# First attention: gate additions on TensorE for one step in four instead of half of every second step

## The edit

Steps with s mod 4 = 1 now have both additions on TensorE (+G with an identity, -G with its negative) and one exp of 1024 columns straight from PSUM; the other three have both on VectorE. The two maps of a step lie in one two-bank tile. The scores of step s+2 go into the banks of step s: after a TensorE step they wait for its exp, and stand behind the background work in the order, just before y of s. `ROOM_A` gives VectorE's background the steps in which it adds nothing.

```diff
-ROOM_A = (0.5, -0.5, 1.1, 0.1, 0.5, 0.1, 1.1, 0.1)
+ROOM_A = (1.4, -0.5, 0.2, 0.2, 1.4, 0.1, 0.2, 0.2)
...
-    pL = [ps(f"pL{i}", p2) for i in range(4)]
+    pL = [p2.enter_context(nc.psum_tensor(f"pL{i}", [128, 2, QT], F32)) for i in range(2)]
...
     def on_pe(s):
-        return s % 2 == 1
+        return s % 4 == 1
...
         def step_l(s):
             if s >= 2:
-                pe.wait_ge(s_s, s - 1)
-                if on_pe(s):
-                    pe.wait_ge(s_p, (s - 2) // 2 + 1)
+                if on_pe(s - 2):
+                    pe.wait_ge(s_e, s - 1)
+                else:
+                    pe.wait_ge(s_s, s - 1 - pe_gates(s - 2))
...
         def step_a(s):
             pe.wait_ge(s_g, s + 1)
-            pe.matmul(pL[2 * (s % 2) + 1][:, :], nident[:, :], Gt[s % G_RING][:, :], start=False,
-                      stop=True, skip_group_check=True).then_inc(s_a, 1)
+            for sg, sign in enumerate((pident, nident)):
+                m = pe.matmul(pL[s % 2][:, sg, :], sign[:, :], Gt[s % G_RING][:, :], start=False,
+                              stop=True, skip_group_check=True)
+            m.then_inc(s_a, 1)
...
+            held = 0 <= s + 2 < NSA and on_pe(s)
...
-            if 0 <= s + 2 < NSA:
+            if 0 <= s + 2 < NSA and not held:
                 step_l(s + 2)
...
                 for label in work.get(("a", s), ()):
                     background(label)
+            if held:
+                step_l(s + 2)
...
-            m = ve.tensor_tensor(sx[:, 0, :], pL[2 * (s % 2)][:, :], gt[:, :], OP.add)
-            if not on_pe(s):
-                m = ve.tensor_tensor(sx[:, 1, :], pL[2 * (s % 2) + 1][:, :], gt[:, :], OP.subtract)
-            m.then_inc(s_s, 1)
+            ve.tensor_tensor(sx[:, 0, :], pL[s % 2][:, 0, :], gt[:, :], OP.add)
+            ve.tensor_tensor(sx[:, 1, :], pL[s % 2][:, 1, :], gt[:, :], OP.subtract).then_inc(s_s, 1)
...
-            if 0 <= s + 1 < NSA:
+            if 0 <= s + 1 < NSA and not on_pe(s + 1):
                 step_s(s + 1)
...
             if on_pe(s):
-                ac.wait_ge(s_a, s // 2 + 1)
-                ac.activation(e[:, 1, :, :], pL[2 * (s % 2) + 1][:, :], AF.Exp).then_inc(s_p, 1)
-                ac.wait_ge(s_s, s + 1)
-                ac.activation(e[:, 0, :, :], Sx[s % S_RING][:, 0, :], AF.Exp).then_inc(s_e, 1)
+                ac.wait_ge(s_a, pe_gates(s + 1))
+                ac.activation(e[:, :, :, :], pL[s % 2][:, :, :], AF.Exp).then_inc(s_e, 1)
```

More of the change, by code:

```diff
@@ L517, in build_program @@
     nident = sb("nident", (128, 128), BF16)
+    pident = sb("pident", (128, 128), BF16)
     Qn2 = sb("Qn", (128, 4, 128), BF16)
@@ L644, in on_pe, with pe_gates @@
     def on_pe(s):
-        return s % 2 == 1
+        return s % 4 == 1
+    def pe_gates(s):
+        return (s + 2) // 4
     def q_lo(t, j):
@@ L669, in build_program @@
     nid_v, z_po, wo_v, rows_v = (sem(n) for n in ("nid_v", "z_po", "wo_v", "rows_v"))
-    qn, s_d, s_g, s_l, s_s, s_a, s_p, s_e, s_y = (
-        sem(n) for n in ("qn", "s_d", "s_g", "s_l", "s_s", "s_a", "s_p", "s_e", "s_y"))
+    qn, s_d, s_g, s_l, s_s, s_a, s_e, s_y = (
+        sem(n) for n in ("qn", "s_d", "s_g", "s_l", "s_s", "s_a", "s_e", "s_y"))
     yev, zz_po, rms_v, yt_po = (sem(n) for n in ("yev", "zz_po", "rms_v", "yt_po"))
@@ L825, in step_l @@
                 js, cs = slice(128 * j, 128 * (j + 1)), slice(QA * jj, QA * (jj + 1))
[L826 to L830, removed]
+                for sg in range(2):
+                    rows = slice(64 * sg, 64 * (sg + 1))
+                    m = pe.matmul(pL[s % 2][:, sg, cs], K[rows, h, js], Q[rows, h, qsl],
+                                  start=jj == 0 or not on_pe(s), stop=not on_pe(s),
+                                  tile_position=(64 * sg, 0), skip_group_check=on_pe(s))
             m.then_inc(s_l, 1)
@@ L1248, in vector_program @@
         ve.wait_ge(d_nid, 16)
+        mark(ve.tensor_copy(pident[:, :], nident[:, :]))
+        ve.wait_ge(v_own, own[0])
         ve.tensor_scalar(nident[:, :], nident[:, :], -1.0, None, OP.mult).then_inc(nid_v, 1)
@@ L1395, in scalar_program @@
                 if r >= G_RING:
-                    ac.wait_ge(s_s, r - G_RING + 1)
                     if on_pe(r - G_RING):
-                        ac.wait_ge(s_a, (r - G_RING) // 2 + 1)
+                        ac.wait_ge(s_a, pe_gates(r - G_RING + 1))
+                    else:
+                        ac.wait_ge(s_s, r - G_RING + 1 - pe_gates(r - G_RING + 1))
                 ac.activation(Gt[r % G_RING][:, :], pD[:, :], AF.Tanh).then_inc(s_g, 1)
@@ L1405, in scalar_program @@
             if on_pe(s):
-                ac.wait_ge(s_a, s // 2 + 1)
-                ac.activation(e[:, 1, :, :], pL[2 * (s % 2) + 1][:, :], AF.Exp).then_inc(s_p, 1)
-                ac.wait_ge(s_s, s + 1)
-                ac.activation(e[:, 0, :, :], Sx[s % S_RING][:, 0, :], AF.Exp).then_inc(s_e, 1)
+                ac.wait_ge(s_a, pe_gates(s + 1))
+                ac.activation(e[:, :, :, :], pL[s % 2][:, :, :], AF.Exp).then_inc(s_e, 1)
             else:
-                ac.wait_ge(s_s, s + 1)
+                ac.wait_ge(s_s, s + 1 - pe_gates(s + 1))
                 ac.activation(e[:, :, :, :], Sx[s % S_RING][:, :, :], AF.Exp).then_inc(s_e, 1)
@@ L1559, in gpsimd_program @@
                 po.wait_ge(s_y, NSA)
-                po.wait_ge(s_s, NSA)
+                po.wait_ge(s_s, NSA - pe_gates(NSA))
                 po.wait_ge(s_e, NSA)
```

## What the kernel has to compute

```python
L1 = einsum('bhnd,bhmd->bhnm', l2norm(q1), l2norm(k1)) * cos_scale     # 8 heads, two score maps each
L2 = einsum('bhnd,bhmd->bhnm', l2norm(q2), l2norm(k2)) * cos_scale
G  = tanh(delta_gain * (L1 - L2))
A1 = softmax(L1 + G)                 # the gate is added to one map
A2 = softmax(L2 - G)                 # and subtracted from the other
y  = (A1 - lambda_full * A2) @ v     # then RMS norm, output projection, residual
...                                  # FFN, causal attention with RoPE, FFN again
```

## Where the time went without the edit

| what | value |
|---|---|
| measured time, median of 3 runs | 1592.57 us (1592.4 to 1593.28) |
| profiled execution, its own time | 1592.44 us; span of its slowest core 1590.9 us |
| steady stretch of the first attention, 530 to 630 us: PE, DVE, ACT busy | 95.41, 81.27, 98.43 us of 100 |
| steps in 430 to 1030 us | 388 tanh in 600 us, 1.546 us a step |
| ACT idle in that stretch | 10.6 us of 600 before its four kinds of instruction |
| one set of four score matmuls (L826, L828) | 700.47 to 700.86 us |
| granted TensorE clock, 430 to 1030 us | 1.00 |

### Profiler output for the unedited kernel

One profiled execution on the slowest core, in us unless ns is written; L12 is line 12 of the kernel. 1 busy time (PEld: TensorE's weight loads), 2 busy tenths in 40 slices (PEclk: granted clock), 3 DMA queues, 4 the chain that ended last, 5 costly groups with the idle time before them and its releaser, 6 DMA issues.

```text
span 1590.9 us, 44212 instructions; the slowest of 8 cores (1578.1 to 1590.9 us)
## 1 busy us (share of the span) xinstructions
PE 1462.1 (92%) x13087; PEld 759.6 (48%) x13312; DVE 1056.0 (66%) x1944; ACT 1217.3 (77%) x1872; POOL 615.1 (39%) x1020
## 2 busy tenths in 40 slices
PE   2899988889999999999999999999899999999998
PEld 1344434545555555555555555544334344444443
DVE  3474558878888888887878888764664644434355
ACT  1674749989999999999999999921256777888830
POOL 3010003435666566565665656663420312000000
PEclk9999999999999999999999999999999999999999
DMA  9714104210121111211101211175221243222225
GB/s 191 133 54 107 54 3 96 102 60 14 27 61 21 54 33 27 62 20 54 34 27 61 47 53 34 27 124 81 70 47 28 51 76 85 60 91 59 90 74 146
DMA packets 135064, 100.88 MB, mean 63 GB/s; under 512 B 101923, under 2 KB 120483, under 8 KB 134838
## 3 DMA queue, kind: packets, MB, share of 16 engines
q1 hardware_dynamic: 118518, 83.16, 19.9%
q0 software_dynamic: 16320, 14.88, 6.7%
HBM read 67.79 MB, written 17.83 MB: 54 GB/s over the span
## 4 chain that ended last, share of the span: by engine, by line
PE 66%; ACT 10%; issue 9%; DVE 9%; DMA 4%; SPq 1%; POOL 1%; DVEq 0%; ACTq 0%; another core or an unknown queue 0%; POOLq 0%
PE pY L860 11%; PE pqk L729 8%; PE pL L826 7%; PE pYb L988 5%; PE pS L964 5%; PE pD L847 5%; ACT E L1412 4%; PE pS L924 3%; PE pB L780 3%; PE pB L808 3%; PE pBc L924 3%; DVE Sx L1231 3%; PE pBb L924 3%; DVE Sx L1233 2%; ACT xn L1442 2%
## 5 line engine op out<-in xcount | busy, mean ns | idle before, releaser
L1231 DVE TENSOR_TENSOR Sx<-pL,Gt 128x512 f32<-128x512 f32 x512 | 352.3, 688 | 146.5 <-PE pL L828 107.4
L1442 ACT ACTIVATE xn<-pS 128x1024 bf16<-128x1024 f32 (+1 forms) x320 | 276.7, 897 | 77.1 <-PE pS L966 66.9
L860 PE MATMUL pY<-V,E 128*128 128x129 bf16 x4096 | 308.8, 221 | 17.9 <-ACT E L1412 7.7
L1399 ACT ACTIVATE Gt<-pD 128x512 bf16<-128x512 f32 x512 | 306.5, 599 | 11.1 <-PE pD L847 3.3
L860 PEld LDWEIGHTS pY<-V,E 128*128 128x128 bf16 x4096 | 255.1, 98 | 98.8 <-issue 57.2
L1412 ACT ACTIVATE E<-Sx 128x1024 bf16<-128x1024 f32 x256 | 271.5, 1061 | 8.8 <-DVE Sx L1233 7.8
L826 PE MATMUL pL<-Q,K 64*128 64x256 bf16 x1024 | 197.7, 273 | 9.5 <-ACT E L1407 1.3
L847 PE MATMUL pD<-Qn,K 128*128 128x256 bf16 x1024 | 195.5, 272 | 11.9 <-ACT Gt L1399 9.5
L828 PE MATMUL pL<-Q,K 64*128 64x256 bf16 x1024 | 199.7, 275 | 0.0
L1233 DVE TENSOR_TENSOR Sx<-pL,Gt 128x512 f32<-128x512 f32 x256 | 174.2, 680 | 0.0
L1409 ACT ACTIVATE E<-Sx 128x512 bf16<-128x512 f32 x256 | 163.2, 637 | 0.7 <-DVE Sx L1231 0.7
(11 more groups left out here) (227 smaller groups left out, 2389.8 us busy)
## 6 DMA issues: line engine op xcount, KB each, us to landing
x<-xN SPq DMA_DIRECT2D x32, 512.0 KB, 4.3
x<-x SPq DMA_DIRECT2D x32, 512.0 KB, 3.4
out<-x SPq DMA_DIRECT2D x16, 512.0 KB, 2.9
x<-fker SPq DMA_DIRECT2D x3, 2048.0 KB
x<-WoT SPq DMA_DIRECT2D x2, 2048.0 KB
qp<-qb SPq DMA_DIRECT2D x128, 32.0 KB, 1.8
w_q<-WqT POOLq DMA_DIRECT2D x2, 1024.0 KB, 24.9
w_k<-WkT POOLq DMA_DIRECT2D x2, 1024.0 KB, 40.2
```

Source lines behind the costliest of these rows:

```text
L860: m = pe.matmul(pY[sg][:, VA * b:VA * (b + 1)], E[s % E_RING][:, sg, jj, 128 * b:128 * (b + 1)], V[:, 2 * k + jj, VA * h:VA * (h + 1)], st ...
L1231: m = ve.tensor_tensor(sx[:, 0, :], pL[2 * (s % 2)][:, :], gt[:, :], OP.add)
L1399: ac.activation(Gt[r % G_RING][:, :], pD[:, :], AF.Tanh).then_inc(s_g, 1)
L1442: ac.activation(EB[s % EB_RING][:, :, q0:QT], pS[s % 2][:, :, q0:QT], AF.Exp, scale=0.125, bias=EXPB_SHIFT).then_inc(b_e, 1)
```

## Forecast, written ahead of the run

ScalarE and TensorE were taken to bound the step together. Some 26 us saved on ScalarE, less about 20 us of bank waits (up to 35), gave 1586 us, between 1568 and 1613.

## On the chip

Run time went up by 0.63%.

The changed kernel took 1602.24 us (1601.61 to 1605.12, 4 runs) against 1592.57 us (1592.4 to 1593.28, 3 runs): ratio 1.0063, 95% interval 1.0048 to 1.0078. It is slower, by 10 us. The forecast was 1586 us, faster.

A forecast was written before the change was run, and what follows sets the result against it.

The forecast's parts named there:

- The missing term: TensorE's gate matmuls over four steps: two before and after the change, so their sum is kept; no cost given.
- The saving: ScalarE, one instruction fewer in every second step: 0.1 us for two steps, some 26 us over 256 pairs.
- average overlap of 80 ns: ScalarE: five instructions of two steps, 3493 ns of durations in 3.09 us, taken to overlap by about 80 ns each.
- held banks: Next scores wait for the TensorE step's whole exp: ScalarE waits up to 0.27 us, 128 times; 20 of 35 us expected.
- ScalarE's other work: Tanh, exp, tanh on ScalarE during the 2.18 us bank path: about 0.48 + 0.95 + 0.48 = 1.91 us.
- What bounds the kernel: ScalarE (98.43 us of 100 busy) and TensorE (95.41) bound the step together; VectorE (81.27) does not.
- The forecast's other side: TensorE stands still up to 0.4 us per four steps behind held scores: about 1612 us; slower by over 0.2%, chance 0.38.

## Afterwards

### Why the prediction was wrong

The main cause: the change took 17 us off ScalarE by merging 256 exps, and the waits in front of ScalarE grew by 27 us. They grew at two places, once each in four steps, by 0.13 and 0.12 us, or about 16 us each over the 128 times; elsewhere they came to about 5 us less. An exp is called late here by what it starts after the 0.48 us that the tanh before it takes to the next start.

One place is the exp two steps after a TensorE step (one with s mod 4 = 1, where TensorE adds both gates in the banks). Its scores could not enter their banks before the TensorE step's exp of 1024 columns had ended, and VectorE's two additions came after that; the exp started 0.22 and 0.15 us late (s mod 8 = 3 and 7), against 0.08 and 0.03 before. With one of these additions left out the kernel took 1586.57 us, 16 us less; with the same addition left out one step earlier, where no exp holds the banks, 1602.32, no less.

The other is the exp of the TensorE step itself, which waited for a second gate matmul and started 0.12 and 0.15 us late, against 0.03 and 0.00 before. Without that matmul the kernel took 1587.26 us; with about as many columns of TensorE work left out elsewhere (half of E times V in steps with s mod 4 = 2), 1602.5 to 1604. Either relief alone makes the changed kernel faster than the one before, but each leaves work out. They are not added here, since both were not tried at once, and with the first the exp of the TensorE step got later (0.20 to 0.21 us). With all work kept and the two gate matmuls put in front of the next scores nothing was gained (1600.6 to 1604.4 us).

- The missing term, the step that failed first. The prediction counted the gate matmuls over four steps, found the same number before and after, and gave them no cost. Two in one step before a single exp are not one each before two exps: the 15 us for this were in no sum, and they turned the sign: without the second gate matmul the changed kernel took 1587.26 us against 1592.57 before.
- The saving, the term that was mis-sized. It forecast 0.1 us for two steps, 26 us, from sums of record durations less an average overlap of 80 ns. With the exps of odd steps cut in two again the kernel took 1616.3 and 1617.4 us, so the cuts cost 15 us; starts in the two traces give 17. The 80 ns were the mean with the waits in it. The same prediction took 0.48 and 0.95 us for a tanh and an exp whose records last 598 and 1059 ns, an overlap of about 0.11 us, where it priced the held banks; with 0.11 in the saving too, 637 + 601 - 1059 - 110 = 69 ns a merge, it would have forecast 18 us. Start-to-start times, which need no overlap, give 0.13 us in four steps, which hold two merges. The Trainium skill, page "ScalarE: Activation LUTs", section "What ACT_TABLE_LOAD costs", gives 186 ns + 0.833 ns a column for an ACTIVATE with immediate scale and bias and an overlap of about 93 ns for neighbours, so about 93 ns for each merge and, as an estimate, 24 us; the measured 0.06 us is less, and the measurement decides.
- The held banks. From the end of the TensorE step's exp to the exp that follows the additions the prediction summed 2.18 us, against 1.91 us of ScalarE's other work; this was right in kind, and so was the place. The trace shows 702.47 to 704.64, 2.17 us. The size expected, 20 us of at most 35, was near to the 16 us that came off with one addition. ScalarE's other work begins with a tanh that starts 0.09 us before the exp's record ends, which the 1.91 left out: in this stretch ScalarE lost 0.34 us, 0.13 of them before the second tanh, whose argument TensorE makes behind the held scores.
- What bounds the kernel. The prediction said that ScalarE and TensorE bound the step together, and VectorE does not. ScalarE is right. TensorE does not bound the step by its total: when matmuls of E times V were left out of every fourth step, its busy time fell from 96.31 to 92.53 us of 100 and the step stayed at 1.567 us. It counts where one of its matmuls stands directly in front of ScalarE. VectorE is busy 79 us of 100 and still has 1.3 us on the path that sets the time in four steps, which a busy share can't show.
- The forecast's other side, 1612 us because TensorE stands still up to 0.4 us behind the held scores, had the direction right but not the mechanism. TensorE idles 21.5 us of 600, 5 less than before, and no more than 7.6 of these in front of scores, 0.08 us in four steps.
- The background list of VectorE, of which the prediction said nothing, helped: with the old one the changed kernel took 1608.72 us.

### What to carry to other kernels

When work is gathered from every second step into every fourth, its total stays and its place does not: walk the chain of the step that receives it, from the last input to the engine that sets the pace. When a consumer reads a PSUM buffer directly, ask when the buffer comes free and what has to follow before the same engine needs the next result. Take what an instruction costs on a busy engine from start to start, not from durations.

### What the runs showed of the hardware

An exp of 512 float32 columns from PSUM took 0.48 us to the next start, one from SBUF 0.52 to 0.54; with 1024 columns 0.92 and 0.95. The prediction took the exp of 1024 columns from PSUM at the 1059 ns of one from Sx.
